# Attention block: the maxima row sent by ScalarE, the order of values and maxima, and the first head's maxima among the chains

## The diff under test

Three edits. The DMA of the maxima row leaves SyncE's program and is issued by ScalarE, at `t` 7 ahead of that step's exponential (for the first head, after the first four chains are read). In steps with `t` 2 and no chain, TensorE does the values matmuls ahead of the next head's first maxima tile. For the very first head, the maxima tiles stand inside chains 2, 3 and 4 and the transposes of v come after the transpose of the maxima; VectorE splits the low part of weight unit 2 between its maxima 3 and 4 and does `v_low` after all of them.

```diff
@@ sync
-            def turn_max(hd):
-                sp.wait_ge(max_copied, hd + 1)
-                sp.dma_start(qb[D:D + 1, hd % 2, :]..., max_row[:].bitcast(F32)).then_inc(max_in, 16)
...
             store_unit(2)
-            turn_max(0)
             store_unit(3)
...
-                turn_max(2 * n + 1)
...
-                if n + 1 < N:
-                    turn_max(2 * n + 2)
@@ scalar
+            def row_of_max(hd):
+                act.wait_ge(max_copied, hd + 1)
+                act.dma_start(qb[D:D + 1, hd % 2, :]..., max_row[:].bitcast(F32)).then_inc(max_in, 16)
...
             for c in chains[2:4]:
                 read_chain(c)
+            row_of_max(0)
             for i in range(NH):
                 v_high(0, i)
...
+                if t == 7 and hd + 1 < HEADS:
+                    row_of_max(hd + 1)
                 if s < TILES:
                     act.wait_ge(scores, s + 1)
@@ vector
-            for m in range(2):
+            for m in range(KT):
                 maximum(0, m, (ps_m, ps_s)[m % 2])
+                if m == 3:
+                    split_low(2)
+            copy_maxima(0)
             for i in range(NH):
                 v_low(0, i)
-            split_low(2)
-            for m in range(2, KT):
-                maximum(0, m, (ps_m, ps_s)[m % 2])
-            copy_maxima(0)
             split_low(3)
@@ tensor
-            for c in chains[0:4]:
-                run_chain(c, range(0, CT))
-            for m in range(KT):
-                wait(pe, max_done, m - 1)
-                max_tile(0, m, (ps_m, ps_s)[m % 2])
-                if m == 1:
-                    for i in range(NH):
-                        turn_v(0, i)
-                if m == 3:
-                    run_chain(chains[4], range(0, CT))
+            early = {2: {4: (0, 1)}, 3: {3: (2,), 6: (3,)}, 4: {2: (4,), 4: (5,), 6: (6, 7)}}
+            for k, c in enumerate(chains[0:5]):
+                first = 0
+                for stop in sorted({*early.get(k, {}), CT}):
+                    run_chain(c, range(first, stop))
+                    first = stop
+                    for m in early.get(k, {}).get(stop, ()):
+                        wait(pe, max_done, m - 1)
+                        max_tile(0, m, (ps_m, ps_s)[m % 2])
             turn_max(0)
+            for i in range(NH):
+                turn_v(0, i)
...
                     if c:
                         run_chain(c, js)
+                    else:
+                        values(s - LAG)
                     if maxes:
                         next_max(hd + 1, maxes[0])
-                    values(s - LAG)
+                    if c:
+                        values(s - LAG)
```

More of the change, by code:

```diff
@@ L322, in load_out_unit @@
                     sp.dma_start(t[:].bitcast(F32), d[j]).then_inc(done, 16)
-            def turn_max(hd):
-                sp.wait_ge(max_copied, hd + 1)
-                sp.dma_start(qb[D:D + 1, hd % 2, :].bitcast(F32).rearrange("o (t p) -> o t p", p=P), max_row[:].bitcast(F32)).then_inc(max_in, 16)
             def spread_rcp(hd):
@@ L615, in o_high @@
                 nc.scalar.activation(high, o_n[:, i, :], ACT.Copy).then_inc(o_hi, 1)
+            def row_of_max(hd):
+                act.wait_ge(max_copied, hd + 1)
+                act.dma_start(qb[D:D + 1, hd % 2, :].bitcast(F32).rearrange("o (t p) -> o t p", p=P),
+                              max_row[:].bitcast(F32)).then_inc(max_in, 16)
             split_high(0)
```

## The program it belongs to

```python
qkv = xs @ in_proj_w.T + in_proj_b           # xs = group norm of x, (8, 1024, 768)
q, k, v = jnp.split(qkv, 3, axis=-1)         # 12 heads of 64
scores = einsum('bhqd,bhkd->bhqk', q, k) / sqrt(64)
attn = softmax(scores, axis=-1)
out = einsum('bhqk,bhkd->bhqd', attn, v)
out = out @ out_proj_w.T + out_proj_b
return x + out
```

## Baseline

| | |
|---|---|
| time, median of 3 | 3797.82 us (3794.8 to 3798.38) |
| profiled execution, time and span | 3787.35 us, 3785.6 us |
| TensorE (PE) busy | 3614.9 us, 95% of the span |
| VectorE / ScalarE / GpSimd busy | 74% / 59% / 65% |
| mean granted TensorE clock | 0.986 of full |
| chain that ended last | PE 75%, DVE 10%, ACT 5%, issue 4%, POOL 3%, DMA 2% |

### Its profile

The page is one execution under the profiler, slowest core; times in us unless marked ns, Lnnn a source line. Parts: engine busy times, 40 slices in busy tenths (PEclk is TensorE's granted clock), DMA queues, the critical chain, the costliest instruction groups (busy, mean ns, idle before and its releaser), DMA issues.

```text
span 3785.6 us, 45148 instructions
## 1 busy us (share of the span) xinstructions
PE 3614.9 (95%) x15968; PEld 2871.5 (76%) x15968; DVE 2803.9 (74%) x2707; ACT 2236.9 (59%) x2422; POOL 2454.9 (65%) x1360
## 2 busy tenths in 40 slices
PE   7888889999999999999999999999999999999998
PEld 5666667777777777777787777877777777777876
DVE  6777777777777777777777777777777777777772
ACT  4655565656665666555656566656565656665652
POOL 2655666766676667666666676667666766676763
PEclk9999999999999999999999999999999999999998
DMA  3322233333332333333332433233333333322343
GB/s 101 96 78 88 84 109 112 108 132 111 118 106 101 129 122 120 103 118 106 121 119 94 140 108 129 98 102 136 113 118 104 106 132 105 126 95 84 120 150 125
DMA packets 184575, 423.25 MB, mean 112 GB/s; under 512 B 21920, under 2 KB 32800, under 8 KB 184352
## 3 DMA queue, kind: packets, MB, share of 16 engines
q1 hardware_dynamic: 184352, 420.37, 32.9%
HBM read 326.18 MB, written 93.72 MB: 111 GB/s over the span
## 4 chain that ended last, share of the span: by engine, by line
PE 75%; DVE 10%; ACT 5%; issue 4%; POOL 3%; DMA 2%; SPq 1%; POOLq 0%; DVEq 0%; ACTq 0%
PE ps_c L885 23%; PE ps_m L915 10%; PE ps_s L994 8%; PE ps_s L996 8%; PE ps_o L945 7%; PE ps_o L948 7%; PE ps_c L903 7%; DVE sums L812 4%; ACT work L650 2%; POOL pl L555 2%; PE ps_m L1025 2%; DVE nmx L736 2%; DMA qb<-max_row 1%; ACT work L661 1%; ACT ph L654 1%
## 5 line engine op out<-in xcount | busy, mean ns | idle before, releaser
L555 POOL TENSOR_TENSOR pl<-work,ph 128x1024 fp32r<-128x1024 f32 x768 | 1873.9, 2440 | 1184.6 <-DVE sums L812 844.2
L650 ACT ACTIVATE work<-ps_s 128x1024 f32<-128x1024 f32 x768 | 785.0, 1022 | 1081.3 <-PE ps_s L996 1077.9
L736 DVE TENSOR_REDUCE nmx<-ps_m 128x1 f32<-128x1024 f32 x764 | 932.4, 1220 | 361.9 <-PE ps_m L915 361.8
L812 DVE TENSOR_TENSOR sums<-sums,work 128x1024 f32<-128x1024 f32 x576 | 890.8, 1547 | 108.0 <-ACT work L650 104.9
L654 ACT ACTIVATE ph<-work 128x1024 fp32r<-128x1024 f32 x768 | 815.2, 1061 | 24.3
L915 PE MATMUL ps_m<-ka,qa 128*128 128x512 f32 x1528 | 504.5, 411 | 97.6 <-POOL qa L517 46.7
L994 PE MATMUL ps_s<-qa,ka 128*128 128x512 f32 x1536 | 515.5, 417 | 33.6 <-DMA qb<-max_row 32.3
L945 PE MATMUL ps_o<-ph,v 128*128 128x512 f32 x1536 | 488.2, 399 | 2.3 <-DVE work L825 2.3
L996 PE MATMUL ps_s<-qb,kb 65*128 65x512 f32 x1536 | 490.1, 401 | 0.0
L948 PE MATMUL ps_o<-pl,v 128*128 128x512 f32 x1536 | 484.9, 397 | 3.4 <-POOL pl L555 3.4
L885 PE MATMUL ps_c<-xh,wqk_h 128*128 128x512 f32 x1152 | 454.3, 394 | 8.8 <-DVE xl L698 7.3
(11 more groups left out here) (144 smaller groups left out, 4598.4 us busy)
## 6 DMA issues: line engine op xcount, KB each, us to landing
w_h<-wo_hi_scratch SPq DMA_DIRECT2D x86, 384.0 KB, 4.3
w_l<-wo_lo_scratch SPq DMA_DIRECT2D x86, 384.0 KB, 5.3
wqk_h<-w_hi_scratch SPq DMA_DIRECT2D x84, 384.0 KB, 4.2
wqk_l<-w_lo_scratch SPq DMA_DIRECT2D x84, 384.0 KB, 4.6
work<-inv_scratch SPq DMA_DIRECT2D x96, 256.0 KB, 3.6
o_scratch<-oh SPq DMA_DIRECT2D x94, 256.0 KB, 2.0
o_scratch<-ol SPq DMA_DIRECT2D x94, 256.0 KB, 2.3
work<-x_dram SPq DMA_DIRECT2D x90, 256.0 KB, 3.0
```

The costliest lines, as they stand in the source:

```text
L555: nc.gpsimd.tensor_tensor(pl[:, s % 2, :], p_f[:, s % 2, :], ph[:, s % PH, :].bitcast(F32), ALU.subtract).then_inc(p_lo, 1)
L650: nc.scalar.activation(p_f[:, s % 2, :], ps_s[:], ACT.Exp, scale=SCALE).then_inc(p_exp, 1)
L736: nc.vector.tensor_reduce(nmx[:, hd % 2, m:m + 1], bank[:], AX_X, ALU.max, negate=True).then_inc(max_done, 1)
L812: nc.vector.tensor_tensor(sums[:], p_f[:, (s - 1) % 2, :] if t == 1 else sums[:], p_f[:, s % 2, :], ALU.add).then_inc(p_sum, 1)
```

## A guess before measuring

TensorE, busy 95% of the span, was taken to bound the kernel, so its idle time counted. Gains of 30 + 5 + 3 less 8 gave 30 us, so 3767 us, range 3751 to 3784.

## Measured

New time over old: 1.0014, so close to no change.

The changed kernel takes 3803.66 us (median of 20 executions, 3794.28 to 3810.45) against 3797.69 us (20 executions, 3794.1 to 3803.7). The ratio is 1.0014, with a 95% interval from 1.0008 to 1.002: slower by a little, and clear of noise. I had forecast 30 us less.

The account below looks back on a forecast made before the run.

Parts of the forecast that it names:

- The queue of SyncE makes the row late, so 30 us come back: At heads' first score matmuls: the row, issued by ScalarE, should be in time except at the first head; about 30 us.
- Chainless steps fill the wait for GpSimd, 5 us: In six first-image chainless steps, values matmuls fill the wait for GpSimd's q copy; about 5 us in all.
- The start gives 3 us: Start phase: maxima among the chains take VectorE's reductions off its end, but the fifth chain waits for weights; 3 us off.
- ScalarE's issue may hold back the exponential; I allow 8 us: Ahead of the exponential: issue mostly hidden, 0.9 us margin; 8 us allowed for heads where VectorE's copy comes late.
- The strongest way to the other side: VectorE's copy late in most heads; about 0.6 us exponential wait in 95 heads, 57 us, 3817 us; chance of slower 0.06.

## Afterwards

### Why the prediction was wrong

**Main cause.** The change made the kernel 0.14% slower (3803.66 us against 3797.69 us) because moving the DMA of the maxima row off SyncE took back more than the two reorderings gained. The row, 4 KB that the first scores of a head need, had been a gate in SyncE's program: the large loads behind it could not start before it. Without the gate, 3 MB of loads start 2.8 us ahead of the 4 KB row, fill the DMA engines (394 GB/s, share 1.05, against 137 GB/s and 0.43 before), and the row lands 4.2 us after its issue. TensorE then waits for it where it had not waited. With the row back on SyncE, and all else as changed, the kernel was 0.18% faster than before; with ScalarE still issuing the row, but SyncE waiting for its landing at the end of each pair, 0.23% faster; there the row landed 1.4 us after its issue at the same place. That one wait is worth about 14 us.

**"The queue of SyncE makes the row late, so 30 us come back."** This is the step that failed. I read it from a count (19 of 96 heads wait) and looked at no single wait. Of the 32.3 us of these waits 18.5 us went and 12.5 us came anew, with a further 2.3 us that the profile puts down to VectorE. There were two main kinds, and a third came with the change (pairs of heads are counted 0 to 5, so pair 5 is the last of an image):

- In the first image four heads waited 3.3 to 3.75 us. SyncE's queue was 1.16 us of it. The rest was VectorE, which copies the maxima behind the split of a weight unit, and the transfer: with the change the row still took 3.7 to 3.9 us from issue to landing in these heads, beside SyncE's writes of weights, against 1.4 to 1.6 us for 64 of the 96 rows. The waits are now 2.4 to 2.9 us. The first image shows what the row's move did give: it gained 14.6 us with it and 8.5 us with the row back on SyncE.
- In pair 5 of the images 2 to 7 SyncE sent the row 2.4 us late, behind a spill and a store (writes of results to DRAM), and TensorE waited 1.45 us. This wait did go. But some 13 us later TensorE needs GpSimd's copy of q, and GpSimd ends it about 18 us after VectorE's copy of the maxima, with the change or without. What TensorE gained it waits there, and the longer wait brings TensorE's clock down.
- At the starts of pairs 3 and 5 of the later images new waits for the row came, of 0.2 to 1.6 us, by the loads that now go ahead of it. So between 500 and 3690 us of the span the waits for the row were 11.7 us before and 12.5 us after, 13 of them in both.

The second point in rows. The kernel before, timeline, pair 5 of the second image; the first matmul of the third step of the second head is at 983.82, with no wait:

```profile
965.57 0.27 DVE L740 CAST max_row<-ps_m 8x128 fp32r<-8x128 f32 x1
...
970.38 0.83 PE L994 MATMUL ps_s<-qa,ka 128*128 128x512 f32 x2 [1.47 <-DMA qb<-max_row]
...
982.84 0.61 POOL L517 CAST qa<-qa 64x512 fp32r<-64x512 f32 x1
...
983.82 0.62 PE L915 MATMUL ps_m<-ka,qa 128*128 128x512 f32 x2
```

The kernel after, the same place:

```profile
951.93 0.27 DVE L740 CAST max_row<-ps_m 8x128 fp32r<-8x128 f32 x1
...
955.12 0.63 PE L995 MATMUL ps_s<-qa,ka 128*128 128x512 f32 x2
...
962.79 5.71 POOL L546 TENSOR_TENSOR pl<-work,ph 128x1024 fp32r<-128x1024 f32 x2
...
968.57 1.49 POOL L508 CAST qa<-qa 64x512 fp32r<-64x512 f32 x1
...
970.21 0.70 PE L914 MATMUL ps_m<-ka,qa 128*128 128x512 f32 x2 [2.99 <-POOL qa L508]
```

From the start of VectorE's copy to the end of the copy of q it is 17.9 us before (965.57 to 983.45) and 18.1 us after (951.93 to 970.06). TensorE's scores start 4.8 us behind VectorE's copy before, 3.2 us after. The wait of 1.47 us is gone, and one of 2.99 us stands behind the same copy of q. That alone would cost nothing. But in the traces pair 5 lost 1.8 us per image, and this loss is TensorE's clock. Five steps of pair 5, from the last of its first head on, as busy time by stretch (granted clock is the third number from the end): before in the third image, after in the second and third, and in the kernel in which SyncE waits for the row, the fourth.

```profile
1419.19:1445.44 26.25, 22.72 (x102) 17.74 (x102) 20.24 (x18) 14.60 (x16) 20.11 (x12) 1.00 0.42 154
950.54:978.08 27.54, 24.24 (x101) 18.97 (x102) 20.45 (x18) 14.71 (x16) 21.01 (x12) 0.94 0.48 172
1410.00:1438.75 28.75, 25.50 (x103) 19.88 (x102) 20.38 (x18) 14.71 (x16) 21.01 (x12) 0.88 0.49 174
1866.94:1892.91 25.97, 22.66 (x103) 17.74 (x103) 20.46 (x18) 14.72 (x16) 21.08 (x12) 1.00 0.44 162
```

Before, these steps took 25.8 to 26.3 us in all six images. With the row sent early by ScalarE they took 26.0 us wherever the clock stayed at 1.00 behind the wait of 3.0 us (six places in the traces of four kernels), 27.3 to 27.6 us at a mean clock of 0.94, and 28.6 to 28.8 us at 0.88; after the change no image was at 1.00. With the row of this place alone sent by SyncE again, the waits of 3.0 us fell to 1.75 us or vanished, and the loss was gone (0.02 us). This part is shown by the traces; the times of the runs don't resolve it.

**"Chainless steps fill the wait for GpSimd, 5 us."** Right in kind, and a little more than I said. In four of the six such steps the wait of 3.9 to 4.1 us became 1.8 us for GpSimd and 1.0 to 1.2 us ahead of the values, and the step was some 2.0 us shorter, 8 us in all. With the row back on SyncE the first image kept 8.5 us.

**"The start gives 3 us."** It gave 1.9 us in the trace of the change and 2.3 us with the row back on SyncE.

**"ScalarE's issue may hold back the exponential; I allow 8 us."** This cost did not come. TensorE waited 0.5 us in all for the exponential. ScalarE did wait 45.3 us in 13 places for VectorE's copy of the maxima, but where one such wait in an image was taken away, by issuing the row behind the exponential in pair 5, the ratio to before stayed at 1.0015. Sending the row by two issues cost about 9 us more, by the trace nearly all of it as later rows. The strongest way to the other side that I named, 57 us of new waits for the exponential, was therefore not what made the kernel slower; that SyncE's loads would start sooner appears nowhere in my prediction.

The Trainium skill has the rule that I should have set beside it. "DMA: Bandwidth & Descriptors", section "Issuing engines are not separate DMA queues", says that DMAs of the scalar, sync and GpSimd engines run on the same 16 DMA engines and interleave; its section "Queues, rings and completion order" says that a DMA engine goes round between the queues that have work, a packet at a time. The trace agrees that a queue of its own does not keep the small transfer clear of a large one: the row landed 4.2 us after its issue behind the loads, and 1.4 us after it with the loads held back. That the turns are by packet no run here shows; if they are, such a packet is more than one record of the trace, for between 1.3 and 4.0 us after the issue the 16 DMA engines began 521 records of the loads, some 33 each, and none of the row.

### What to carry to other kernels

A wait in an in-order DMA queue is also a gate for everything behind it. Before a small, urgent transfer is moved to another queue, list what stood behind it and ask when that will start now; if it is a big load, hold it until the small one has landed. And follow each wait that you mean to remove to the next meeting with another engine: if that engine is itself the limit there, the gain ends there, so count single waits by place and not a total. Two waits that became one longer wait are not the same time: look at the clock that TensorE was granted behind it.

### What I had not expected of the hardware

**TensorE's clock after a short wait.** A wait of 1.5 to 3 us in a stream that is otherwise busy was enough to bring the granted clock down, but not each time. Busy time by stretch, the kernel after behind its wait of 2.99 us in the second image (PE clock is the third number from the end):

```profile
971.80:974.00 2.20, 2.20 (x7) 1.74 (x6) 1.03 (x2) 0.33 (x1) 1.90 (x1) 0.50 0.86 334
```

A granted clock of 0.50 is 1.2 GHz of 2.4. The pair of matmuls of one score pass took 1.06 us there, and 0.63 us elsewhere. The kernel after fell to 0.50 behind this wait in all six images 2 to 7. The kernel before did so behind its wait of 1.45 to 1.47 us in images 2, 4 and 6, and stayed at 1.00 in 3, 5 and 7. There it cost nothing: the slow step took 6.4 us instead of 4.8, but in the same images the wait for GpSimd two steps on was missing, and that step took 4.4 us instead of 6.4. The waits of 1.2 to 1.6 us at the starts of pair 3 in the kernel after were followed by a clock of 1.00, the one of 2.3 us in the sixth image by a step at 0.73.

**GpSimd beside VectorE.** The same `pl` operation of GpSimd took 2.4 us at most places; of the two that took 5.71 us together in pair 5 after the change one had 3.4 us, and the copy of q behind them took 1.49 us instead of 0.61 us. VectorE was at work on `sums` in both stretches (1.67 and 2.28 us there, 1.2 us in about half of its places). The kernel before has such long ones too, 33 of `pl` and 11 of the copy, so they are not of the change's making. No run was made to separate the two engines.
